# A mixture-of-experts kernel: other stationary operands in the gate products, expert 3 split before the tiles, a halved first tile and a reordered end

**Profile.** One profiled execution on the slowest core, in us unless ns is written; L12 is line 12 of the kernel. 1 busy time (PEld: TensorE's weight loads), 2 busy tenths in 40 slices (PEclk: granted clock), 3 DMA queues, 4 the chain that ended last, 5 costly groups with the idle time before them and its releaser, 6 DMA issues.

```text
span 277.1 us, 4975 instructions
## 1 busy us (share of the span) xinstructions
PE 263.9 (95%) x1342; PEld 214.7 (77%) x1342; DVE 132.4 (48%) x297; ACT 128.5 (46%) x244; POOL 111.6 (40%) x93
## 2 busy tenths in 40 slices
PE   6999999999988999999999999999999999999980
PEld 2659887888866787888888888888888888888860
DVE  2874847999748766563232332323233332323210
ACT  4376856544175874744343333434343433334330
POOL 0013120000814466464655456464644655442433
PEclk9999999999999999999999999999999999999997
DMA  6999899891969998556566575566475656665365
GB/s 220 405 412 482 306 435 386 308 344 49 329 234 340 407 337 195 112 94 115 108 106 126 82 148 89 105 118 125 97 117 112 107 120 95 108 112 70 38 78 76
DMA packets 17574, 52.98 MB, mean 191 GB/s; under 512 B 2384, under 2 KB 2400, under 8 KB 17200
## 3 DMA queue, kind: packets, MB, share of 16 engines
q0 software_dynamic: 8848, 21.06, 40.9%
q1 hardware_dynamic: 8704, 31.62, 30.2%
HBM read 38.26 MB, written 22.28 MB: 218 GB/s over the span
## 4 chain that ended last, share of the span: by engine, by line
PE 89%; DVE 4%; ACT 3%; DMA 1%; issue 1%; POOLq 1%; SPq 0%; ACTq 0%
PE bank L1013 18%; PE bank L880 16%; PE bank L1068 12%; PE bank L1070 12%; PE bank L1069 12%; PE bank L1052 5%; PE bank L1059 3%; DVE weights L588 3%; PE bank L867 2%; DMA wt_raw<-in_wT 1%; PE bank L868 1%; PE bank L908 1%; PE bank L932 1%; PE bank L995 1%; PE bank L915 1%; ACT weights L455 1%
## 5 line engine op out<-in xcount | busy, mean ns | idle before, releaser
L846 POOL DMA_INDIRECT out<-scaled,idx_s x39 | 61.9, 1587 | 80.7 <-ACT scaled L541 41.5
L1068 PE MATMUL bank<-weights,yt_hi 128*128 x156 | 64.6, 414 | 1.1 <-DVE yt_lo L588 1.1
L833 POOL DMA_INDIRECT yg<-y_rows,idx_g x39 | 43.5, 1114 | 50.8 <-issue 44.6
L1070 PE MATMUL bank<-weights,yt_hi 128*128 x156 | 61.1, 392 | 0.0
L1069 PE MATMUL bank<-weights,yt_lo 128*128 x156 | 60.8, 390 | 0.0
L1013 PE MATMUL bank<-weights,it_hi 128*128 x160 | 55.1, 387 | 0.8 <-ACT scaled L541 0.8
L588 DVE TENSOR_TENSOR yt_lo<-bank,yt_hi 128x512 fp32r<-128x512 f32 x39 | 27.0, 692 | 57.0 <-ACT yt_hi L560 57.0
L560 ACT CAST yt_hi<-bank 128x512 fp32r<-128x512 f32 x39 | 22.9, 588 | 49.5 <-PE bank L1052 49.4
L555 ACT ACTIVATE inter<-bank 128x256 f32<-128x256 f32 x39 | 15.0, 385 | 52.1 <-PE bank L1070 52.1
L784 DVE TENSOR_TENSOR inter<-inter,bank 128x256 f32<-128x256 f32 x39 | 16.4, 420 | 46.9 <-ACT inter L555 46.9
L1013 PEld LDWEIGHTS bank<-weights,it_hi 128*128 128x128 f32 x160 | 29.8, 188 | 7.0 <-issue 1.1
(11 more groups left out here) (152 smaller groups left out, 293.2 us busy)
## 6 DMA issues: line engine op xcount, KB each, us to landing
raw<-in_experts SPq DMA_DIRECT2D x24, 512.0 KB, 11.0
y_rows<-y_sb SPq DMA_DIRECT2D x16, 256.0 KB, 4.9
out<-in_x SPq DMA_DIRECT2D x8, 512.0 KB, 10.9
x_raw<-in_xT SPq DMA_DIRECT2D x7, 512.0 KB, 10.6
y_rows<-in_x SPq DMA_DIRECT2D x2, 1536.0 KB, 21.1
wt_raw<-in_wT SPq DMA_DIRECT2D x4, 256.0 KB, 4.6
w_nat<-in_w SPq DMA_DIRECT2D x1, 1024.0 KB, 7.7
yg<-y_rows,idx_g POOLq DMA_INDIRECT x39, 4.3
```

Of the source, the lines that this page charges most:

```text
L833: pool.indirect_dma_start(yg[:, s], None, y_rows, bass.IndirectOffsetOnAxis(idx_g[:, t:t + 1], 0)).then_inc(yg_in[s], 16)
L846: pool.indirect_dma_start(out, bass.IndirectOffsetOnAxis(idx_s[:, t:t + 1], 0), scaled[:, s], None, compute_op=ALU.add).then_inc(added[s], 16)
L1068: mm(ps_h[par][:], yt_hi[:, par, k], hi(e_up, k), start=(k == 0), stop=False)
L1070: final = mm(ps_h[par][:], yt_hi[:, par, k], lo(e_up, k), start=False, stop=(k == KD - 1))
```

**Timings so far.**

| what | before |
|---|---|
| time, median of 3 runs (lowest, highest) | 279.19 us (278.59, 280.02) |
| profiled execution: its own time, its span | 278.96 us, 277.1 us |
| busy: PE, DVE, ACT, POOL | 263.9, 132.4, 128.5, 111.6 us |
| share of PE in the chain that ended last | 89% |
| granted TensorE clock, mean | 0.995 |
| split of a pair: ACT (L455), DVE (L588), mean | 1.06 us, 1.22 us |
| PE idle longest before L1059, L1068 | 1.1 us, 1.1 us |

**Task.**

```python
# x: (8, 256, 512); W: (512, 512); 8 adapters of rank 16; 8 experts, top 2, M = 256
y = x @ W.T + scalings[a] * ((x @ A[a].T) @ Bm[a].T)     # a = adapter of the batch row
logits = y @ w_gate                                      # (2048, 8)
top_logits, top_idx = top_k(logits, 2)
weights = softmax(top_logits)
# each token goes to its two experts:
h0, h1 = y @ wi_0[e], y @ wi_1[e]                        # 512 -> 256 each
out = x + sum(weights[e] * ((silu(h0) * h1) @ wo[e]))    # 256 -> 512
```

**Modification.** The gate products take W and B as the stationary operand and the 8 columns of w_gate as the moving one, so that their results need no copies and no transposes. Expert 3 is split before the tiles; pair 12 and 13 are split in steps 0 and 1, and VectorE's part of pairs 15 and 19 one step later. The last y block is copied by VectorE. The first tile's transposes go to two banks, and its split is made in halves, each of which lets half of the up product go ahead. In step 1 the transposes of inter stand behind the first quarter of the up product. In the last tile's down product the four products with it_hi come first; the down product before it is interrupted after four of its six products for the last transposes. The scatters wait for t_scaled last, and the last three load their registers ahead.

```diff
-EARLY_PAIRS = 3 * PAIRS
-LATE_PAIRS = {-1: (9,), 0: (10, 11), 1: (12, 13), 2: (14, 15), 3: (16, 17), 4: (18, 19), 5: (20,), 6: (21,), 7: (22,), 8: (23,)}
+EARLY_PAIRS = 4 * PAIRS
+LATE_PAIRS = {0: (12,), 1: (13,), 2: (14, 15), 3: (16,), 4: (17,), 5: (18, 19), 6: (20,), 7: (21,), 8: (22,), 9: (23,)}
+
+LOW_LATER = (15, 19)
...
             def store_y(tb):
-                sp.wait_ge(y_copied, tb + 1)
+                if tb == BLOCKS - 1:
+                    sp.wait_ge(last_y_copied, 1)
+                else:
+                    sp.wait_ge(y_copied, tb + 1)
                 sp.dma_start(y_rows[tb * P:(tb + 1) * P, :], y_sb[:, tb % Y_SLOTS]).then_inc(y_stored[tb % Y_SLOTS], 16)
...
-            act.wait_ge(g8_done, 1)
-            nc.scalar.copy(g8[:, 0:D], ps_g8[0]).then_inc(g8_copied, 1)
-            act.wait_ge(g8_done, 2)
-            nc.scalar.copy(g8[:, D:], ps_g8[1]).then_inc(g8_copied, 1)
-            split_x(2)
             act.wait_ge(w_gate_done, 1)
             for s in range(2):
                 final = nc.scalar.copy(a_hl[:, s, :, AROWS:AROWS + EXPERTS], ps_wg.rearrange("p (k e) -> p k e", k=KD))
             final.then_inc(w_gate_hi, 1)
+            split_x(2)
             split_x(3)
...
-            for tb in range(6, BLOCKS):
+            for tb in range(6, BLOCKS - 1):
                 copy_y(tb)
                 if tb == 6:
 
                     nc.scalar.activation(silu_in[:], sconst[:, 0:1], ACT.Silu)
-                if tb - 3 < EARLY_PAIRS:
+                if tb - 3 < 3 * PAIRS:
                     split_pair(tb - 3)
+                if tb == 13:
+                    for u in range(3 * PAIRS, EARLY_PAIRS):
+                        split_pair(u)
...
-                    nc.scalar.copy(yt_hi[:, (par + 1) % 2], ps_yt[(par + 1) % 2][:].rearrange("p (k n) -> p k n", k=KD)).then_inc(t_yt_hi, 1)
+                    k = slice(0, KD)
+                    whole = ps_yt[(par + 1) % 2][:].rearrange("p (k n) -> p k n", k=KD)
+                    if known(t) and t == -1:
+
+                        nc.scalar.copy(yt_hi[:, 0, 0:KD // 2], whole[:, 0:KD // 2]).then_inc(half_yt_hi, 1)
+                        k = slice(KD // 2, KD)
+                        whole = ps_h[1][:].rearrange("p (k n) -> p k n", k=KD)
+                    nc.scalar.copy(yt_hi[:, (par + 1) % 2, k], whole[:, k]).then_inc(t_yt_hi, 1)
...
+            dve.wait_ge(y_done, BLOCKS)
+            dve.wait_ge(y_stored[(BLOCKS - 1) % Y_SLOTS], 16 * ((BLOCKS - 1) // Y_SLOTS))
+            V.tensor_copy(y_sb[:, (BLOCKS - 1) % Y_SLOTS], ps_y[(BLOCKS - 1) % Y_RING][:]).then_inc(last_y_copied, 1)
+
             def step(t, par):
                 if ok(t - 1):
                     dve.wait_ge(t_silu, t)
                     V.tensor_tensor(inter[:], inter[:], ps_h[(par + 1) % 2][:, M:2 * M], ALU.mult).then_inc(t_inter, 1)
+                for u in late_pairs(t - 1):
+                    if u in LOW_LATER:
+                        split_pair(u)
                 if ok(t + 1):
+                    s = (par + 1) % 2
+                    k = slice(0, KD)
+                    whole = ps_yt[s][:].rearrange("p (k n) -> p k n", k=KD)
+                    if known(t) and t == -1:
+                        dve.wait_ge(half_yt_hi, 1)
+                        low(yt_lo[:, 0, 0:KD // 2], whole[:, 0:KD // 2], yt_hi[:, 0, 0:KD // 2]).then_inc(half_yt_lo, 1)
+                        k = slice(KD // 2, KD)
+                        whole = ps_h[1][:].rearrange("p (k n) -> p k n", k=KD)
                     dve.wait_ge(t_yt_hi, t + 2)
-                    s = (par + 1) % 2
-                    low(yt_lo[:, s], ps_yt[s][:].rearrange("p (k n) -> p k n", k=KD), yt_hi[:, s]).then_inc(t_yt_lo, 1)
+                    low(yt_lo[:, s, k], whole[:, k], yt_hi[:, s, k]).then_inc(t_yt_lo, 1)
                 if ok(t - 1):
                     dve.wait_ge(t_it_hi, t)
                     s = (par + 1) % 2
                     low(it_lo[:, s], ps_it[:, 0:M].rearrange("p (k n) -> p k n", k=KM), it_hi[:, s]).then_inc(t_it_lo, 1)
                 for u in late_pairs(t):
-                    split_pair(u)
+                    if u not in LOW_LATER:
+                        split_pair(u)
...
+            def others(t):
+
+                return pool.value_load(wait_i[0:1, t:t + 1], min_val=16, max_val=16 * TILES)
+
+            def scatter(t, before):
                 s = t % 2
-                if t >= 1:
-                    before = pool.value_load(wait_i[0:1, t:t + 1], min_val=16, max_val=16 * TILES)
-                pool.wait_ge(t_scaled, t + 1)
                 if t == 0:
                     pool.wait_ge(out_is_x, 16 * BLOCKS // 2)
                 pool.wait_ge(added[s], 16 + 16 * (t // 2))
                 if t >= 1:
                     pool.wait_ge(added[1 - s], before)
+                pool.wait_ge(t_scaled, t + 1)
                 carry_wait()
                 pool.indirect_dma_start(out, bass.IndirectOffsetOnAxis(idx_s[:, t:t + 1], 0), scaled[:, s], None,
                                         compute_op=ALU.add).then_inc(added[s], 16)
 
             for t in range(EARLY_TILES):
                 gather(t)
-            for t in range(1, TILES + 3):
-                if EARLY_TILES <= t + 3 < TILES:
+            for t in range(1, TILES):
+                if t + 3 < TILES:
                     gather(t + 3)
                 if 0 <= t - 3:
-                    scatter(t - 3)
+                    scatter(t - 3, others(t - 3) if t > 3 else None)
+
+            waits = [others(t) for t in range(TILES - 3, TILES)]
+            for t in range(TILES - 3, TILES):
+                scatter(t, waits[t - TILES + 3])
...
-            for k in range(KD):
-                final = mm(ps_g8[0], wg[:, k], w_nat[:, k], start=(k == 0), stop=(k == KD - 1))
-            final.then_inc(g8_done, 1)
+            for c in range(KD):
+                for k in range(KD):
+                    mm(ps_wg[:, c * EXPERTS:(c + 1) * EXPERTS], w_nat[:, k, c * P:(c + 1) * P], wg[:, k], start=(k == 0), stop=(k == KD - 1))
             pe.wait_ge(b_nat_in, 16)
             for k in range(KD):
-                final = mm(ps_g8[1], wg[:, k], b_nat[:, k], start=(k == 0), stop=(k == KD - 1))
-            final.then_inc(g8_done, 1)
-            base(1, 0, (0, 1))
-            pe.wait_ge(g8_copied, 2)
-            for c in range(KD):
-                nc.tensor.transpose(ps_wg[:, c * EXPERTS:(c + 1) * EXPERTS], g8[:, c * P:(c + 1) * P], const(C_EYE, EXPERTS, EXPERTS))
-            nc.tensor.transpose(ps_g, g8[:, D:], const(C_EYE, EXPERTS, EXPERTS)).then_inc(w_gate_done, 1)
-            base(1, 0, (2, 3))
+                final = mm(ps_g, b_nat[:, k], wg[:, k], start=(k == 0), stop=(k == KD - 1))
+            final.then_inc(w_gate_done, 1)
+            base(1, 0)
...
             def last_down(t, par, e):
+
+                order = [n for n in range(3 * KM) if n % 3 != 1] + [n for n in range(3 * KM) if n % 3 == 1]
                 for half in range(2):
-                    for n in range(3 * KM):
-                        final = down_product((ps_o[par], ps_h[1 - par])[half], par, e, n, slice(half * D // 2, (half + 1) * D // 2))
+                    for n in order:
+                        if n == 1:
+                            pe.wait_ge(t_it_lo, t - 1)
+                        final = down_product((ps_o[par], ps_h[1 - par])[half], par, e, n, slice(half * D // 2, (half + 1) * D // 2),
+                                             n == order[0], n == order[-1])
                     final.then_inc(t_down, 1)
+
+            def turn_inter(t):
+
+                pe.wait_ge(t_inter, t)
+                if t - 1 >= 1:
+                    pe.wait_ge(t_it_lo, t - 1)
+                for k in range(KM):
+                    final = nc.tensor.transpose(ps_it[:, k * P:(k + 1) * P], inter[:, k * P:(k + 1) * P], ident)
+                final.then_inc(t_it, 1)
 
             def step(t, par):
                 if ok(t):
-                    for e in range(EXPERTS):
-                        if FIRST_TILE[e] == t:
-                            split(e)
                     e_up = expert_of(t)
                 if ok(t - 2):
                     e_down = expert_of(t - 2)
-                    pe.wait_ge(t_it_lo, t - 1)
+                    if t - 2 == TILES - 1:
+                        pe.wait_ge(t_it_hi, t - 1)
+                    else:
+                        pe.wait_ge(t_it_lo, t - 1)
                     if t - 2 >= 2:
                         pe.wait_ge(t_scaled, t - 3)
                     if t < TILES:
                         down(t, par, e_down, range(3 * KM))
                     elif t == TILES:
-                        down(t, par, e_down, range(3 * KM - 1))
+                        down(t, par, e_down, range(4))
                     else:
                         last_down(t, par, e_down)
                 if ok(t + 1):
                     if t + 1 >= 2:
                         pe.wait_ge(t_yt_lo, t)
```

(46 more changed lines are left out.)

**Forecast.** TensorE, busy for 95% of the span, was taken to set the end; -0.8 +2.5 -0.9 -0.6 = +0.2 us gave 279.4 us, and with a possible clock fall (281.4 us) weighed in 279.7 us, range 276.8 to 282.6 us.

**Outcome.** Run time went up by 2.1%.

| | before | after |
|---|---|---|
| time, median (lowest, highest) | 278.89 us (278.52, 280.02) | 285.51 us (282.14, 286.12) |
| ratio to before, 95% interval | | 1.0207 [1.0171, 1.0243] |
| profiled execution: time, span | 278.96 us, 277.1 us | 286.12 us, 284.3 us |
| granted clock, mean | 0.995 | 0.971 |

What follows compares the result with a forecast made beforehand.

Steps and rivals of the forecast that it cites:

- Gate products: Start of the kernel: 40 narrow loads take 4.6 us with the gap before them instead of 5.4 us, -0.8 us.
- Pair 12 ahead of tile 0's Silu: Step 1: Silu waits for pair 12's load and split, moving the transposes from 85.2 to about 88.4 us; +2.5 us net.
- the sum: Whole kernel: -0.8 +2.5 -0.9 -0.6 = +0.2 us, or 279.4 us, before the possible clock fall is weighed in.
- the way to slower: Tile 1: some 4.8 us of idle drops the clock to 1.2 GHz for some 4 us of products, giving 281.4 us.
- the likeliest case: Whole kernel: time stays the same, chance 0.42; the terms without a clock fall give 279.4 us.
- The halves: First tile: making its split in halves takes about 0.8 us from its 1.1 us wait.
- Later steps: Tiles after step 1: the later two waits vanish, -0.9 us.
- End: Last product need not wait for it_lo (0.79 us today) and the scatter's waits are passed earlier; -0.6 us.

**Why the prediction was wrong.**

The measured time is 285.51 us, 2.1% slower than before (95% interval 1.7% to 2.4%); forecast was no change, 279.7 us, with a range up to 282.6 us (one of the four runs, with 282.14 us, lies in it). Two things make the slowdown, and in both TensorE's clock falls. The narrow gate products let it fall to 1.2 GHz (+2.5 us at the start, by the traces). And pair 12, the first weights of expert 4, split ahead of tile 0's Silu, leaves TensorE idle for 4.9 us and then running at 1.2 GHz (+6.0 us at the first tiles). With the gate products alone put back the kernel took 282.18 us, with pair 12 alone split one step later 278.39 us, with both 276.42 us.

- **Gate products: forecast -0.8 us, measured +2.5 us. This step failed.** The count was right: 40 loads, and the first 32 took 3.70 us, 0.116 us each. What the forecast left out is what such products do to the clock. TensorE's busy share was 1.00 all the while, yet the granted clock went from 1.00 to 0.50 at 15.3 us and came back at about 22 us; the last eight narrow instructions and most of the twelve wide products behind them ran at 1.2 GHz. The twelve wide products started 0.43 us apart, where others in the same kernel start 0.23 us apart. At full clock the stretch would take about 8.2 us (an estimate: 40 times 0.116 us, and 3.6 us for the products behind them, as in the run with wide products among the narrow ones), 0.4 us less than the 8.6 us before; so the clock cost about 2.9 us. That the narrow products are the cause is shown by a run with ten wide products added among them: more work, a clock of 1.00 and 9.3 us for the stretch, not 11.1 us. With the gate products put back it took 8.6 us, again at 1.00. The Trainium skill (TensorE: Matmul & The Clock Gate, section "What's actually happening") says that a clock gate sets TensorE's speed by how busy it has been and that activity releases the throttle. The trace agrees that the clock follows what the engine does, but the profile's busy share did not show it: it stood at 1.00 while the clock fell.

- **Pair 12 ahead of tile 0's Silu: the path was right; the fall of the clock, which the sum left out, is what failed here.** ScalarE waits for the load of pair 12 and splits it, VectorE splits it too, and only then comes tile 0's multiply. Forecast were 4.8 us of idle and +2.5 us net, with 2 us more, for some 4 us of products, if the clock fell; that gave 281.4 us and was named as the way to slower, but kept out of the likeliest case. In the profiled run there were 4.9 us of idle and +3.5 us net of the waits that the kernel before had there. And the clock did fall, at 90.4 us, 3.5 us after TensorE's last product, for another +2.5 us: the products behind the gap started 0.43 us apart until about 97 us, 5.4 us of products. The 1.0 us that the net has above the forecast was not in every run. In this one the load of pair 12 took 4.2 us to land and not 3.4 us, and its issue came 4.3 us after tile 0's transposes began (4.0 us in the kernel before), since VectorE had to split expert 3's last pair, whose load landed 7.2 us after its issue, ahead of copying the last y block. With the gate products alone put back, and with wide products added among them, pair 12 landed after 3.3 and 3.1 us, the idle stretch was 4.0 and 3.9 us and the net 2.1 us, a little under the forecast. The clock fell behind it in both all the same, and what these first tiles took beyond the net was 2.8 and 1.6 us. The halves, priced at 0.8 us, shortened the first tile's wait by 0.3 us in the profiled run and by 0.7 us in the four others (0.4 us for 1.1 us); that wait is not on the path to the multiply, which goes through the load of pair 12. The Trainium skill (same page, section "HAM oscillation — how this bites in real kernels") describes it: a wait for a transfer makes the engine throttle, and the next tile starts at the low clock. The trace agrees, with 4.9 us of idle and 0.43 us a product. With the split one step later there is no such wait, the clock stays at 1.00 there, and the time is 7.1 us lower than that of the changed kernel.

- **Later steps: right in kind, too small.** Forecast was -0.9 us, the two later waits for the multiply themselves; measured -1.7 us. Two steps of the kernel before took 5.48 and 5.51 us, and with VectorE's splits thinned they take 4.77 us like all others, so that each wait cost 0.7 us and not the 0.45 us that stood beside it, some 1.5 us of the 1.7 us.

- **End: this step failed too, by little.** Forecast was -0.6 us; measured +0.4 us. The forecast took the 0.79 us that TensorE idles ahead of the last down product for a wait for it_lo, the low half of the last inter; the profile lays them to another release, ScalarE's scaled. The first product of the last down product starts 1.4 to 1.5 us after the transposes before it in both kernels (1.43 us before, 1.54 us after), although it no longer waits for it_lo: it_hi was done at 274.59 us and the product started at 275.29 us. TensorE's weight loads stand idle there for 1.10 us before and 1.06 us after, for nothing that the profile shows; what fills that time was not tested. The last scatter starts 0.8 to 0.9 us after its input is scaled, as before, though its other waits are passed ahead, and from its start to the end of the span it takes 5.9 us, before 5.6 us.

With both losses taken out, that is with the gate products put back and pair 12 split one step later, the kernel is 0.85% faster than before (interval 0.6% to 1.1%), 2.3 us. Part of this gain is seen in the trace: the first tile's wait is 0.4 us and not 1.1 us, and the waits of 2.1 us for the multiply are gone. What each of the remaining parts of the change gives was not separated. The gain was hidden under two losses that together cost about four times as much (9.1 us, from 285.51 to 276.42 us).

**What to carry to other kernels.**

A product that is cheap by its columns may be dear by the clock: a busy share of 1.00 on TensorE does not keep the clock up, so look at the granted clock of the stretch and price the products behind it too. When a wait is moved to an in-order engine, ask what stands behind it in that engine's queue and when the transfer can land at the earliest; here a split put one step too early held back the Silu of a tile whose weights had long been there. An idle stretch of TensorE like those of 3.9 to 4.9 us here is to be priced with the slow products after it, which added 1.6 to 2.8 us to the 2.1 to 3.5 us of the stretch itself.

**What the runs showed of the hardware that was not expected.**

The granted clock fell from 1.00 to 0.50 inside a stretch in which the windows give TensorE as busy for 1.00 of the time and its weight loads for 1.00 as well (14 to 17 us); with ten products of 512 columns among the 40 narrow ones it stayed at 1.00. And the kernel with these ten products more, 0.22 us each, ran that stretch 1.8 us faster (9.32 for 11.11 us). The low clock behind the idle stretch at tile 1 lasted 6.8 us in the changed kernel and with the gate products put back, but 3.4 us with the wide products among them, though all three have the same products there.
